# First layer of a four-layer recurrent kernel: expert weights read from PSUM by VectorE, two experts late; ScalarE rounds the outer products; blocks written out

**Profile.** The page is one execution under the profiler, slowest core; times in us unless marked ns, Lnnn a source line. Parts: engine busy times, 40 slices in busy tenths (PEclk is TensorE's granted clock), DMA queues, the critical chain, the costliest instruction groups (busy, mean ns, idle before and its releaser), DMA issues. The chain is left out here.

```text
span 2475.0 us, 47606 instructions
## 1 busy us (share of the span) xinstructions
PE 2055.3 (83%) x12728; PEld 1514.9 (61%) x12729; DVE 1736.6 (70%) x4625; ACT 1077.3 (44%) x2213; POOL 1231.7 (50%) x1285
## 2 busy tenths in 40 slices
PE   3898888898589999999954777785799999998994
PEld 2555555555466666668953556564566666666994
DVE  5777776677677777764456686776888888886444
ACT  3333333333145666665542332322354455454663
POOL 2344443344355655653553343343487777775444
PEclk9998999899589999999986787785899999999997
DMA  7200000000110000002230000001100000000223
GB/s 247 91 1 0 0 0 0 0 0 0 47 43 13 12 10 12 12 13 69 74 110 15 0 0 0 0 0 56 39 12 11 10 10 8 10 10 26 72 70 128
DMA packets 43206, 76.27 MB, mean 31 GB/s; under 512 B 8966, under 2 KB 32646, under 8 KB 42118
## 3 DMA queue, kind: packets, MB, share of 16 engines
q1 hardware_dynamic: 29644, 52.97, 6.4%
q0 software_dynamic: 9216, 19.94, 2.4%
q10 hardware_dynamic: 4224, 2.10, 0.3%
HBM read 52.96 MB, written 35.00 MB: 36 GB/s over the span
## 5 line engine op out<-in xcount | busy, mean ns | idle before, releaser
L842 DVE CUSTOM_DVE_ANT_0 psum<-psum,causal_q 128x512 f32<-128x512 f32 (+3 forms) x1024 | 472.9, 521 | 79.5 <-PE psum L1059 74.8
L578 ACT ACTIVATE probs<-psum 128x384 f32<-128x384 f32 (+1 forms) x768 | 348.1, 526 | 197.6 <-PE psum L1083 195.9
L448 POOL TENSOR_SCALAR qm<-q,head_mask 16x512 fp32r<-16x512 f32 x256 | 177.7, 705 | 269.5 <-PE psum L1083 186.3
L1059 PE MATMUL psum<-k,qm 96*128 96x256 f32 (+2 forms) x1024 | 249.9, 350 | 54.4 <-DVE neg_max L842 33.1
L509 POOL DMA_INDIRECT y_rows<-probs,to_row x160 | 155.4, 971 | 189.4 <-ACT probs L647 162.4
L1059 PEld LDWEIGHTS psum<-k,qm 96*128 96x128 f32 x1024 | 171.1, 192 | 113.8 <-issue 29.0
L1083 PE MATMUL psum<-qm,k 128*128 128x256 f32 (+2 forms) x1024 | 228.4, 345 | 0.0
L439 POOL TENSOR_SCALAR qm<-q,head_mask 96x512 fp32r<-96x512 f32 x256 | 188.6, 739 | 73.7 <-DVE q L810 66.8
L1103 PE MATMUL psum<-probs,vs 128*32 128x128 f32 (+3 forms) x2048 | 191.0, 446 | 3.9 <-DVE probs L852 3.3
L1308 POOL TENSOR_SCALAR u_hi<-u 128x1152 fp32r<-128x1152 f32 x64 | 84.7, 1324 | 214.1 <-DVE u L1334 212.7
L163 PE MATMUL psum<-xnT_hi,wup_hi 128*128 128x512 f32 x274 | 149.8, 547 | 43.4 <-issue 16.6
(11 more groups left out here) (271 smaller groups left out, 4916.2 us busy)
## 6 DMA issues: line engine op xcount, KB each, us to landing
xs<-sorted SPq DMA_DIRECT2D x84, 144.0 KB
probs<-y_rows SPq DMA_DIRECT2D x32, 256.0 KB, 4.0
wup<-l_wup SPq DMA_DIRECT2D x2, 2048.0 KB, 7.7
wdn<-l_wdn SPq DMA_DIRECT2D x2, 2048.0 KB, 7.8
y_rows<-probs,to_row POOLq DMA_INDIRECT x160, 2.2
stage<-l_wup SPq DMA_DIRECT2D x17, 128.0 KB, 2.3
x_res<-L_attn_x ACTq DMA_DIRECT2D x8, 256.0 KB, 6.8
sorted<-tok,place POOLq DMA_INDIRECT x128, 2.4
```

The costliest lines, as they stand in the source:

```text
L448: pool.tensor_scalar(qm[96:112, h % QM, :], q4[96:112, gr, :].bitcast(F32), g["head_mask"][96:112, h:h + 1], 1.0, ALU.mult, ALU.mult).then ...
L578: act.activation(probs[:, h % RH, at:at + n], bank[c][:, lo:lo + n], ACT.Exp, scale=float(HD) ** -0.5).then_inc(s["probs"].sem, 1)
L842: dve.tensor_tensor_reduce(src[:, lo:lo + n], src[:, lo:lo + n], g["causal_q"][:, T - n:T], -1.0, 3e38, ALU.add, ALU.min, neg_max[:, h // ...
L1059: last = pe.matmul(out[:, lo:lo + n], qm[0:96, h % QM, i * P:(i + 1) * P], k4[0:96, gr, 0:n], start=lo == 0, stop=True, skip_group_check=True)
```

**Old kernel.**

| | before |
|---|---|
| median of 3 runs (lowest to highest) | 2470.39 us (2468.84 to 2475.57) |
| profiled execution: its own time, span | 2476.94 us, 2475.0 us |
| granted TensorE clock, mean of the span | 0.909 |
| busy in the span: PE, DVE, ACT, POOL | 83%, 70%, 44%, 50% |
| SiLU by ScalarE (L1570), 128x512 from PSUM | 599 ns mean, x137, 214.2 us idle before it |
| `u_hi` by GpSimd (L1308), layers 0 and 2 | 1324 ns mean, x64 |
| `u_lo` by GpSimd (L1343) | 2929 ns mean, x48 |

**Task.**

```python
# attention, by token and head (phi(a) = elu(a) + 1)
num = tril(phi(q) phi(k)^T) v          # as running sums of the outer products phi(k) x (v, 1)
y   = num / (den + 1e-6)
s   = y @ w_proj.T
# experts, by token: sigmoid scores, the best 8 of 16, normalised and scaled
h  = silu(x @ w_gate[e].T) * (x @ w_up[e].T)
f  = sum_e combine[token, e] * (h @ w_down[e].T) + shared expert
x_new = x + s * silu(f)                # as the kernel combines the two
```

**Change tried.**

`c_all` and ScalarE's copy into it are gone: VectorE multiplies `hid_raw` with bank 7 in PSUM, for all 16 experts, so GpSimd has none of them any more. In its turn `k` TensorE now does `gate(k)`, `up(k)`, `select_weights(k - 2)`, `down(k - 3)`; a `select_weights` waits for the `hid` before it, since there is one bank 7. `u_hi` in layer 0 goes from GpSimd to ScalarE. The router's products move from the block's begin to the end of the block before, into bank 3; the last `queries_keys_values` goes there too; the addition to `x` moves into the next block. The loops of layers 0 and 2 are written out, and the last block leaves out what it did for a block behind it.

```diff
-        def scaled(engine, b, k):
-            engine.wait_ge(s["hid_raw"].sem, s["hid_raw"].now(b, k + 1))
-            engine.wait_ge(s["c_all"].sem, s["c_all"].now(b, k))
...
-            engine.tensor_tensor(hid[:, k % 2, :], hid_raw[:, k % 4, :], c_all[:, k % 2, :],
-                                 ALU.mult)\
...
 (gpsimd)
                 for i in range(NB):
-                    linear_gpsimd_u(pool, s, m, b, i)
                     linear_u_lo(pool, s, m, b, i)
-                prep_gpsimd(pool, s, m, b + 1)
-                for k in BY_GPSIMD:
-                    scaled(pool, b, k)
+                if b < B - 1:
+                    prep_gpsimd(pool, s, m, b + 1)
...
-            with pool.Fori(0, B) as b:
+            for b in range(B):
 (scalar)
-                    act.activation(c_all[:, k % 2, :], bank[7][:, :], ACT.Copy)\
-                        .then_inc(s["c_all"].sem, 1)
+                def u_high(i):
+                    act.wait_ge(s["u"].sem, s["u"].now(b, i + 1))
+                    act.wait_ge(s["s_ps"].sem, s["s_ps"].before(b, NB))
+                    act.activation(m["u_hi"][:, i, :], m["u"][:, i % 2, :], ACT.Copy)\
+                        .then_inc(s["u_hi"].sem, 1)
...
+                for k in range(3, NE):
                     gate_silu(b, k)
-                    weights(k)
+                    if k in (3, 6, 8):
+                        u_high({3: 1, 6: 2, 8: 3}[k])
 (vector)
+            def scaled(b, k):
+                dve.wait_ge(s["c_ps"].sem, s["c_ps"].now(b, k))
+                dve.wait_ge(s["hid_raw"].sem, s["hid_raw"].now(b, k + 1))
...
+                dve.tensor_tensor(hid[:, k % 2, :], hid_raw[:, k % 4, :], bank[7][:, :], ALU.mult)\
+                    .then_inc(s["hid"].sem, 1)
...
+                choose()
                 linear_vector_phi(dve, s, m, b, 0, bank)
-                choose()
                 linear_vector_phi(dve, s, m, b, 1, bank)
+                linear_vector_u(dve, s, m, b, 0)
+                chosen_experts()
                 raw(b, 1)
                 combine()
+                if b:
+                    new_x(b - 1)
...
+                for k in range(3, NE):
+                    raw(b, k)
+                    scaled(b, k - 2)
+                    if k == 4:
+                        sums(0)
+                    if k == 5:
+                        divide(0)
+                        linear_vector_u(dve, s, m, b, 2)
...
+                scaled(b, NE - 2)
+                scaled(b, NE - 1)
 (tensor)
+                for k in range(3, NE):
                     gate(b, k, u)
-                    select_weights(k)
...
                     up(b, k, u)
-                    down(k - 1)
+                    select_weights(k - 2)
+                    down(k - 3)
+                    if k == 4:
+                        pe.wait_ge(s["x_new"].sem, s["x_new"].before(b, 1))
+                        sums(0)
+                    if k == 6:
+                        sums(1)
+                    if k == 9:
+                        sums(2)
...
+                select_weights(15)
+                down(14)
+                if b < B - 1:
+                    gate(b + 1, 0, 1 - u)
                 select_weights(16)
                 down(15)
                 down(16)
...
+                    queries_keys_values(b + 1, 0)
+                    logits(b + 1)
...
 (each engine of layers 0 and 2)
-            with pe.Fori(0, B // 2) as it:
-                body(2 * it, 0)
-                body(2 * it + 1, 1)
+            for b in range(B):
+                body(b, b % 2)
```

More of the change, by code:

```diff
@@ L1250 @@
 UB = UW // 3
-BY_VECTOR = (1, 2, 3, 4, 5, 6, 7, 8, 16)
-BY_GPSIMD = (9, 10, 11, 12, 13, 14, 15)
 LIN = dict(qkv_ps=NB, e_qk=NB, v_one=NB, e_min=NB, phi=NB, u=NB, u_hi=NB, u_lo=NB, s_ps=NB, w=NB, num=NB,
@@ L1463, in linear_moe_layer @@
         silu = sb("silu", [P, 2, T], F32)
-        c_all = sb("c_all", [P, 2, T], F32)
         hid_raw = sb("hid_raw", [P, 4, T], F32)
@@ L1467, in linear_moe_layer @@
         s = signals(sems, layer, **PREP, **LIN, lg_ps=1, lg_exp=1, route=16, c_scaled=1, cT_ps=1,
-                    c_hi=1, c_lo=1, gate_ps=NE, up=NE, silu=NE, c_ps=E16, c_all=E16, hid_raw=NE,
-                    hid=len(BY_VECTOR), hid_p=len(BY_GPSIMD), dn=NE, updT=1)
+                    c_hi=1, c_lo=1, gate_ps=NE, up=NE, silu=NE, c_ps=E16, hid_raw=NE, hid=E16, dn=NE,
+                    updT=1)
         setup = sems.new(f"setup_{layer}")
@@ L1479, in linear_moe_layer @@
         N_SMALL = 16 * len(small)
[L1481 to L1486, removed]
-        def scaled(engine, b, k):
-            engine.wait_ge(s["hid_raw"].sem, s["hid_raw"].now(b, k + 1))
-            engine.wait_ge(s["c_all"].sem, s["c_all"].now(b, k))
[L1492 to L1495, removed]
-            engine.tensor_tensor(hid[:, k % 2, :], hid_raw[:, k % 4, :], c_all[:, k % 2, :],
-                                 ALU.mult)\
-                .then_inc(s["hid_p" if k in BY_GPSIMD else "hid"].sem, 1)
         block = ctx.enter_context(nc.Block())
@@ L1582, in body @@
             def body(b, u):
[L1584 to L1592, removed]
-                    act.activation(c_all[:, k % 2, :], bank[7][:, :], ACT.Copy)\
-                        .then_inc(s["c_all"].sem, 1)
+                def u_high(i):
[3 more added lines that the diff above has]
+                        .then_inc(s["u_hi"].sem, 1)
                 act.preload_act_table_set(EXP_LN)
-                linear_scalar(act, s, m, b, 0, bank)
                 act.wait_ge(s["lg_ps"].sem, s["lg_ps"].now(b, 1))
                 act.activation(lg_exp[:, :, :],
-                               bank[7][:, 0:NB * E16].rearrange("p (i e) -> p i e", i=NB),
+                               bank[3][:, 3 * D:3 * D + NB * E16].rearrange("p (i e) -> p i e", i=NB),
                                ACT.Exp, scale=-1.0).then_inc(s["lg_exp"].sem, 1)
-                for i in range(1, NB):
+                for i in range(NB):
                     linear_scalar(act, s, m, b, i, bank)
                 gate_silu(b, 1)
+                u_high(0)
                 gate_silu(b, 2)
@@ L1610, in body @@
                     .then_inc(s["c_hi"].sem, 1)
[L1611 to L1623, removed]
+                for k in range(3, NE):
                     gate_silu(b, k)
-                    weights(k)
-                    if k == 11:
+                    if k in (3, 6, 8):
+                        u_high({3: 1, 6: 2, 8: 3}[k])
+                    if k == 11 and b < B - 1:
                         prep_scalar(act, s, m, b + 1, bank[3], "xnT")
@@ L1635, in body @@
                 act.activation(m["s_t"][:, :], bank[0][:, :], ACT.Copy).then_inc(s["s_t"].sem, 1)
-                gate_silu(b + 1, 0)
+                if b < B - 1:
+                    gate_silu(b + 1, 0)
                 act.wait_ge(s["dn"].sem, s["dn"].now(b, NE))
@@ L1640, in body @@
                     .then_inc(s["gate"].sem, 1)
-            with act.Fori(0, B // 2) as it:
-                body(2 * it, 0)
-                body(2 * it + 1, 1)
+            for b in range(B):
+                body(b, b % 2)
         @block.vector
@@ L1673, in raw @@
                 elif k >= 5:
-                    wait_hid(dve, b, k - 4)
+                    dve.wait_ge(s["hid"].sem, s["hid"].now(b, k - 4))
                 out = hid_raw[:, k % 4, :] if k else hid[:, 0, :]
@@ L1677, in raw, with new_x @@
                     .then_inc(s["hid_raw"].sem, 1)
+            def scaled(b, k):
+                dve.wait_ge(s["c_ps"].sem, s["c_ps"].now(b, k))
+                dve.wait_ge(s["hid_raw"].sem, s["hid_raw"].now(b, k + 1))
+                if k >= 2:
+                    dve.wait_ge(s["dn"].sem, s["dn"].now(b, k - 1))
+                else:
+                    dve.wait_ge(s["dn"].sem, s["dn"].before(b, NE))
+                dve.tensor_tensor(hid[:, k % 2, :], hid_raw[:, k % 4, :], bank[7][:, :], ALU.mult)\
+                    .then_inc(s["hid"].sem, 1)
+            def new_x(b):
+                dve.wait_ge(s["updT"].sem, s["updT"].now(b, 1))
+                xb = g["x"][:, b * NB:(b + 1) * NB, :]
+                dve.tensor_tensor(xb, xb, bank[2][:, :].rearrange("p (i d) -> p i d", i=NB),
+                                  ALU.add).then_inc(s["x_new"].sem, 1)
             raw(0, 0)
@@ L1703, in choose, with chosen_experts @@
                         done(dve.max(top[:, i, :], biased[:, i, :]))
+                def chosen_experts():
                     route(7)
@@ L1740, in divide @@
                     linear_vector_divide(dve, s, m, b, i, 1e-6)
+                choose()
                 linear_vector_phi(dve, s, m, b, 0, bank)
-                choose()
                 linear_vector_phi(dve, s, m, b, 1, bank)
+                linear_vector_u(dve, s, m, b, 0)
+                chosen_experts()
                 raw(b, 1)
                 combine()
+                if b:
+                    new_x(b - 1)
```

(135 more changed lines are left out.)

**Effect.** Change in run time: -2.5%.

The changed kernel takes 2407.34 us (median of 4 runs, 2405.85 to 2410.69) against 2471.59 us: the ratio is 0.9745, with a 95% interval of 0.9723 to 0.9768, so 64 us less. The forecast was 2425 us, 2390 to 2458.

The account below looks back on a forecast made before the run. TensorE was taken to bound the first layer, VectorE close behind. Idle time and clock gave 6.5 us a block, 52 in eight, less 16 for the tail, plus 9 for the last blocks: 45 us, so 2425 us, 2390 to 2458.

Parts of the forecast that it names:

- TensorE's idle time falls from 9.1 to about 4.5 us a block: Layer 0's blocks: TensorE's waits, nearly all for VectorE, GpSimd or the SiLU, were expected to fall from 9.1 to about 4.5 us.
- the router's earlier start: Head of each block: starting the router earlier was to shorten TensorE's stall there; no separate size was given.
- Sixteen multiplications at 685 ns, the copies gone, GpSimd relieved: VectorE's multiplications from PSUM: 11.0 us a block against 12.5; GpSimd loses 9 us a block of multiplications, ScalarE sixteen copies.
- The clock gives back 2 us a block: TensorE in a block: with fewer gaps the granted clock should dip less, counted as 2 us a block.
- Two microseconds a block off for the longer tail: Block's end: two weights and two downs behind the last up cost an estimated 2 us a block, 16 in all.
- Nine microseconds for the work that the last blocks leave out: Last blocks of layers 0 and 2: work left out there was to gain some 9 us.
- The strongest way to the other side: VectorE's list of sixteen multiplications and attention sums paces the block: 2.5 us more a block, 2490 us; slower had chance 0.10.

**Why the prediction was right in direction, and which steps of it missed.**

**The main cause.** Of the 68.1 us between the two profiled executions (64 between the medians) 63.5 were gained in layer 0, by two gains, and 7.9 in layer 2; other stretches gave 3.3 back. Writing the loops out, done alone, shortened layer 0 by 27.9 us (638.2 to 610.3): over seven blocks TensorE was idle for 10.5 us less and busy with the same products for 16.5 us less, at a higher mean clock. Reading the weights from PSUM together with the later order and the rest gave the other 35.6 (610.3 to 574.7). That second gain comes from the two together: the operand in PSUM in the old order made a block 4.3 us longer (69.2 to 73.5), the new order and the rest with the copies in SBUF made it 9.0 us longer (to 78.1), and only all of it made it 4.2 us shorter (to 65.0). Of the rest, the rounding on ScalarE is worth at most 0.7 us a block, and the router's new place was not tried alone. One expert of delay in place of two gives 66.2, so most of the order's worth is there with one.

**TensorE's idle time falls from 9.1 to about 4.5 us a block.** Measured: 9.2 to 5.3. The mechanism was right for the down products, whose 27.9 us of waiting in seven blocks went to nothing. But not all of the idle time was other engines' work, as the prediction had it: 2.5 to 2.7 us at the heads of the third, fifth and seventh block were VectorE standing for code as it turned its loop, under GpSimd's name: a packet of instructions moves in each of these gaps, and with the loops written out the gaps are gone. And the router's earlier start did not shorten the stall at the block's head, the step that failed here. The wait for the routing, 9.7 us in seven blocks before (at `select`, for `c_t`), is 14.1 in six (at the transposes, for `c_tok`): 2.4 us a block instead of 1.4, while the wait for the SiLU there fell from 1.7 to 0.8. The head of the changed kernel shows why (timeline of GpSimd, VectorE and TensorE in one block):

```profile
243.05 2.62 POOL L1341 TENSOR_TENSOR u_lo<-u,u_hi 128x1152 fp32r<-128x1152 f32 x1 [1.73 <-ACT u_hi L1564]
...
243.28 2.42 DVE L1702 TENSOR_SCALAR c_scaled<-c_inv 128x4 f32<-128x4 f32 x1
245.74 0.23 DVE L1706 TENSOR_TENSOR c_tok<-c_raw,c_scaled 128x64 f32<-128x64 f32 x1
...
246.02 1.02 PE L1851 MATMUL psum<-ident,c_tok 128*16 128x128 f32 x4 [2.36 <-DVE c_tok L1706]
```

The change makes `u` earlier, so `u_lo` now runs while VectorE does the routing. An operation on 128x4 that took 170 ns before takes 2425 beside GpSimd, and TensorE waits for it. The granted clock of that stretch (241.3 to 249.4 us) is 0.79: after the wait products run at the lower level, 1.2 GHz, 0.63 us each instead of 0.39. With the rounding back on GpSimd `u_lo` starts 0.5 us earlier in the block and meets another link of the same chain: `c_raw` takes 2.21 us instead of 0.21, the 128x4 operation 170 ns again, and TensorE still waits 2.1 us.

**Sixteen multiplications at 685 ns, the copies gone, GpSimd relieved.** The price was right: 678 ns. What it was worth was not to be had from prices, since the operand alone lost time.

**The clock gives back 2 us a block.** This term was mis-sized: the same matmuls were busy 64.0 us a block before and 59.7 after, 4.2 us less, at a mean clock of 0.93 and 0.97. Not all of that need be the clock: 0.07 of 73.2 us and 0.03 of 65.0 are 5.1 and 2.0 us lost to it, an estimated 3 us given back.

**Two microseconds a block off for the longer tail.** From the last `up` product of a block to the first multiplication of the next it takes 6.8 us instead of 4.1, so the tail is longer. But the selects and downs in it are missing further ahead, and the whole block fell by 7.6 us (72.65 to 65.0) where the sum gave 4.5; taking the tail off again was a mistake.

**Nine microseconds for the work that the last blocks leave out.** This step failed. From layer 0's last down product to layer 1's first transpose it is 17.5 us before (620.7 to 638.2) and 17.0 after (557.7 to 574.7): half a microsecond. The whole last block, to the same mark, fell from 87.7 to 79.1 us, 8.6, so about 1 us more than the other blocks did. Layer 2's gain lies between its blocks, 310.7 to 302.0 us from the first to the last weight load of the products that take its means, and not at its end. What the prediction did not price was the written-out loop itself, 27.9 us in layer 0 when it is done alone.

**The strongest way to the other side: VectorE paces the block, since select waits for the hid before it.** That happened with the operand in PSUM and the old order, 73.5 us a block. With `select` behind `up` it did not, two experts late (65.0) or one (66.2).

So the total was 18 us better than forecast. The loop was left out of the sum, and the clock was too small in it; of the two terms that should not have been there, the 16 us taken off for the tail and the 9 added for the last blocks, each hid a part of the other. That the sum came so near is in part luck.

**What to carry to other kernels.**

A wait is worth checking against the engine it names: where that engine had ended microseconds before, and the place is the head of a loop's turn, look for packets of instructions in that gap, write the loop out and look again, before anything else is moved. An operand and an order are tried together when the operand ties a buffer to another engine: reading a PSUM bank in place of copying it out lengthens the bank's life, and here it paid only once the next write to it had been moved behind other work. Before an engine's work is moved forward, see what it will run beside: 2.6 us of GpSimd beside an operation of 0.17 us made it last 2.4 and put TensorE on hold, and the granted clock of that stretch was 0.79.

**What the runs showed that was not expected.**

Layer 3 has the same code in all eight kernels, and took 760.8 to 792.5 us. VectorE's line 852 there in the kernel before, with only the loops written out, and with the copies back (count; ns shortest/median/longest; then idle time before it):

```profile
L852 DVE TENSOR_TENSOR probs<-probs,far x242: 275/412/2958, 1762.2 to 2246.5; 128x256 f32<-128x256 f32 x121
...
  issue: 10.7, 5
```

```profile
L852 DVE TENSOR_TENSOR probs<-probs,far x242: 275/410/2957, 1732.6 to 2196.3; 128x256 f32<-128x256 f32 x121
```

```profile
L852 DVE TENSOR_TENSOR probs<-probs,far x242: 275/412/2966, 1798.4 to 2296.2; 128x256 f32<-128x256 f32 x121
...
  issue: 20.9, 10
```

In the hardware loop of layer 3 VectorE stands about 2.1 us with nothing that the profile shows it to wait for: once a turn before (779.4 us), never with the loops written out (761.0 us), twice a turn with the copies back (792.5 us). What moves meanwhile is code: in each of the five gaps of the kernel before and of the ten with the copies back one packet of instructions or more starts on queue 14, and over the stretches of the three fences that queue moves 39, 14 and 38 such packets. The kernel after has five such gaps (10.9 us), each with its packet, and the one with PSUM in the old order none, with 760.8 us. What differs is the code ahead of the loop, so the place of the loop in the code is the likeliest reason for how often it is fetched, but that was not tried by itself. A change in one layer can thus be charged or credited with 18 us of another: of the 50 us that writing out the loops gave, 18.4 were of this kind, and the change itself gave 64 without any of them.
